# A four-batch decoder layer: the second batch's state-space part moved beside the first batch's scores, with the passes rotated to match

## The diff under test

The loop is written out. The second batch's whole state-space part is put between the steps of the first batch's scores, all 16 heads. Each of two passes then takes queries, maxima and scores of batch b, the experts of b-1, and the state-space part of b+1, from projections to the output norm. The third batch-pair keeps scores and experts only. Waits are on constants; the per-batch copy `scb` goes; `q32`, `ecs`, `clow` and `x1bo` get buffers of their own; the second batch's state-space part uses other PSUM banks. Some of the set-up (key and query weights' high parts) moves from ScalarE to VectorE, and its place in the order changes.

```diff
-        ecs = pr[0:NS, 0, 0:NH, :]
-        clow = pr[0:NS, 0, NH, :]
-        q32 = dd
-        x1bo = res[0]
+        SUM_ROWS = ((M[2], F[1]), (M[2], Y))
+        X_TURNED = ((F[3], M[2]), (M[2], Y))
...
-        AT_COLUMNS, AT_GATE, AT_NORM, AT_QUERY, AT_MAX, AT_SPLIT, AT_ROWS, AT_SCORE = (
-            range(0, 2), range(2, 4), range(4, 6), range(6, 8), range(8, 10), range(10, 11), range(11, 12),
-            range(12, 16))
+        AT_COLUMNS, AT_QUERY, AT_MAX, AT_SPLIT, AT_ROWS, AT_SCORE, AT_STATES, AT_GATE, AT_NORM = (
+            range(0, 1), range(1, 2), range(2, 4), range(4, 5), range(5, 6), range(6, 10), range(10, 12),
+            range(12, 14), range(14, 16))
...
+            def second_batch_beside_first():
+                pe.wait_ge(su["high_x"], 1)
+                pe.wait_ge(su["low_x"], 1)
+                project_x(1)
+                x1_columns(0)
+                sums(1)
...
+                queries(0)
+                project_z(1)
+                ends(1)
+                token_scores(0, 0)
+                token_scores(0, 1)
+                sums_as_rows(1, 0)
+                token_scores(0, 2)
+                sums_as_rows(1, 1)
+                token_scores(0, 3)
+                maxima_as_rows(0)
+                x_by_tokens(1, 0)
+                for h in range(0, 4):
+                    scores(0, h)
+                x_by_tokens(1, 1)
+                products(1)
...
+                attention_out(0)
+            def queries_and_maxima(b, m):
+                columns(m)
+                x1_columns(b)
...
+                logits(m)
+                units(m, AT_COLUMNS)
+                queries(b)
+                units(m, AT_QUERY)
...
+            def scores_and_next(b, m):
+                n = b + 1
+                project_x(n)
+                for h in range(HA // 2, HA):
+                    scores(b, h)
...
+                project_z(n)
+                attention_out(b)
+                x_by_tokens(n, 0)
+                b_by_tokens(n)
+                products(n)
+                x_by_tokens(n, 1)
+                updates(n)
+                reach(pe, "gz_r", n, NH)
+                units(m, AT_STATES)
+                outputs(n)
+                units(m, AT_GATE)
+                project_out(n)
+                units(m, AT_NORM)
+                experts_end(m)
+            def last_scores(b, m):
+                for h in range(HA // 2, HA):
+                    scores(b, h)
+                    units(m, at_last_score(h))
...
+                values(b, G - 1)
+                units(m, AT_NORM)
+                experts_end(m)
+                attention_out(b)
...
-            with pe.Fori(1, NB) as b:
-                front(b, b - 1)
-            second_half(NB - 1, None)
-            attention_out(NB - 1)
+            first_batch()
+            second_batch_beside_first()
+            for b in range(1, NB - 1):
+                queries_and_maxima(b, b - 1)
+                scores_and_next(b, b - 1)
+            queries_and_maxima(NB - 1, NB - 2)
+            last_scores(NB - 1, NB - 2)
             columns(NB - 1)
...
+                masked_products(1)
+                states(1)
+                low_experts()
+                gated(1)
+                add_tokens(1)
+                divide(0)
+                normalise(0, 1, x1)
+                add_attention(0)
+                normalise(1, 0, res[1])
...
+                units(m, AT_NORM[1:])
+                statistics(2, m)
+                normalise(2, m, res[2])
...
+                low_columns(m)
+                x1_low(b)
+                units(m, AT_COLUMNS)
```

More of the change, by code:

```diff
@@ L217, in decoder_kernel, with reach, sums_ready @@
         done = {n: sem(n) for n in counts}
[L219 to L231, removed]
+        def reach(eng, name, b, k):
+            if b >= 0 and k > 0:
+                eng.wait_ge(done[name], counts[name] * b + k)
+        def sums_ready(eng, b):
+            eng.wait_ge(su["end_exp"], 1 if b == 0 else 2)
         def row(b):
-            return bass.ds(b * L, L)
+            return slice(b * L, (b + 1) * L)
         PARTS = (slice(0, 1), slice(1, NB))
@@ L302, in _ @@
             lower_c(0)
[L303 to L311, removed]
+            load_tokens(1)
+            lower_c(1)
+            load_tokens(2)
+            for m in range(NB - 2):
+                lower_c(m + 2)
+                if m + 3 < NB:
+                    load_tokens(m + 3)
+                store(m)
+            for m in range(NB - 2, NB):
+                store(m)
             sp.wait_ge(stored, 16 * NB)
@@ L461, in b_by_tokens, with products, updates @@
                 mm.then_inc(done["btT"], 1)
+            def products(b):
+                pe.wait_ge(c_low, 16 * (b + 1))
+                if b == BESIDE:
+                    reach(pe, "gz_r", b, 2)
+                for c in range(NT):
+                    mm = pe.matmul(bank(GDOT, b)[:, c * P:(c + 1) * P], xs[0:NS, 2, c * P:(c + 1) * P],
+                                   clow[:, c * P:(c + 1) * P], start=True, stop=True)
+                mm.then_inc(done["gdot"], 1)
+            def updates(b):
+                reach(pe, "bw_r", b, 6)
+                reach(pe, "xtok_r", b, 2)
+                for h in range(NH):
+                    for c in range(NT - 1):
+                        mm = pe.matmul(bank(UPDATE, b)[h][0:NS, c * P:(c + 1) * P], bw[:, h, c, :],
+                                       xtok(h, c), start=True, stop=True)
+                    mm.then_inc(done["upd"], 1)
@@ new lines, in outputs @@
+            def outputs(b):
+                for h in range(NH):
+                    reach(pe, "m_r", b, 2 if b == BESIDE else h + 1)
+                    for c in range(NT):
+                        pe.matmul(bank(YDOT, b)[h][:, c * P:(c + 1) * P], xtok(h, c), dd[:, h, c * P:(c + 1) * P],
+                                  start=(c == 0), stop=False)
+                for h in range(NH):
+                    reach(pe, "csd_r", b, h + 1)
+                    reach(pe, "s_r", b, 6)
+                    for c in range(1, NT):
+                        mm = pe.matmul(bank(YDOT, b)[h][:, c * P:(c + 1) * P], st[:, h, c - 1, :],
+                                       ecs[:, h, c * P:(c + 1) * P], start=False, stop=(c == NT - 1))
+                    mm.then_inc(done["ydot"], 1)
@@ new lines, in project_out, with x1_columns @@
+            def project_out(b):
+                reach(pe, "yg_r", b, 2)
+                for t in range(NT):
+                    for h in range(NH):
+                        mm = pe.matmul(bank(WOUT, b)[:, t * D:(t + 1) * D], y1[:, h, t * P:(t + 1) * P],
+                                       wout[:, h, :], start=(h == 0), stop=(h == NH - 1))
+                mm.then_inc(done["wout_d"], 1)
+            def x1_columns(b):
+                reach(pe, "norm0", b, 4)
+                for t in range(NT):
+                    mm = pe.transpose(F[3][:, t * P:(t + 1) * P], x1[:, t, :], ident)
+                mm.then_inc(done["x1T"], 1)
@@ new lines, in queries, with token_scores @@
+            def queries(b):
+                reach(pe, "x1h", b, 1)
+                reach(pe, "x1l", b, 1)
+                for g in range(G):
+                    if b == 0 and g == 2:
+                        pe.wait_ge(su["val_in"], 1)
+                    split3(F[g][:, :], wqH[:, g * P:(g + 1) * P], wqL[:, g * P:(g + 1) * P],
+                           x1H[:, :], x1L[:, :], done["qdot"])
+            def token_scores(b, t):
+                if t == 0:
+                    reach(pe, "copies", b, 4)
+                for g in range(G):
+                    i = t * G + g
+                    if t == 0:
+                        reach(pe, "qst_r", b, g + 1)
+                    else:
+                        reach(pe, "tmax", b, i - 3)
+                    pe.matmul(F[g][:, 0:J * S], qst[:, g, t * P:(t + 1) * P],
+                              kst[:, J * g:J * g + J, :].rearrange("p j s -> p (j s)"),
+                              start=True, stop=True).then_inc(done["tsc"], 1)
@@ new lines, in first_batch @@
+            def first_batch():
+                pe.wait_ge(ld_w, 16)
+                steps(0)
+                pe.wait_ge(su["high"], 3)
+                pe.wait_ge(su["low"], 3)
+                project_x(0)
+                project_z(0, (0,))
+                sums(0)
+                project_z(0, (1,))
+                ends(0)
+                pe.wait_ge(su["zero"], 5)
+                pe.wait_ge(su["sel"], 1)
+                for h in range(NH):
+                    sums_as_rows(0, h)
+                x_by_tokens(0, 0)
+                products(0)
+                x_by_tokens(0, 1)
+                b_by_tokens(0)
+                updates(0)
+                outputs(0)
+                keys()
+                steps(1)
+                pe.wait_ge(ld_late, 80)
+                project_out(0)
+                values_in()
@@ new lines, in second_batch_beside_first @@
```

(286 more changed lines are left out.)

627 lines of the change are left out of this document (205 added, 422 removed).

## The computation

```python
x = layernorm(x + state_space(x))       # project to z, x, B, C; 4-tap convolution; silu; scan; gate by silu(z); W_out
x = layernorm(x + attention(x, ctx))    # 16 heads of 8, 77 keys; softmax(q k / sqrt(8)) v; Wo
x = layernorm(x + experts(x))           # 8 experts, all computed, weighted by the top two of the router

def experts(x):
    p = softmax(x @ router_w.T)
    top_w, top_e = top_k(p, 2)
    c = sum(one_hot(top_e, 8) * (top_w / sum(top_w)))
    return sum((silu(x @ w1[e].T) * (x @ v1[e].T)) @ w2[e] * c[:, e] for e in range(8))
```

## Baseline

| | us |
|---|---|
| median of 3 runs (lowest, highest) | 429.75 (429.61, 431.14) |
| the profiled execution's own time | 430.36 |
| its span | 428.6 |
| TensorE busy (share, granted clock of full speed) | 357.5 (83%, 0.892) |
| VectorE busy | 287.1 (67%) |
| ScalarE busy | 200.4 (47%) |
| GpSimd busy | 105.1 (25%) |

### Its profile

One profiled execution on the slowest core, in us unless ns is written; L12 is line 12 of the kernel. 1 busy time (PEld: TensorE's weight loads), 2 busy tenths in 40 slices (PEclk: granted clock), 3 DMA queues, 4 the chain that ended last, 5 costly groups with the idle time before them and its releaser, 6 DMA issues.

```text
span 428.6 us, 6449 instructions
## 1 busy us (share of the span) xinstructions
PE 357.5 (83%) x1988; PEld 270.0 (63%) x1988; DVE 287.1 (67%) x678; ACT 200.4 (47%) x466; POOL 105.1 (25%) x125
## 2 busy tenths in 40 slices
PE   4676887994998999976989999859989998399981
PEld 3566753453887777345877775448877772278871
DVE  3867585598688952788988653986979523565652
ACT  4758124773136355792155567751263554024441
POOL 6130440117013212235041213170132122102223
PEclk9858667997699999996999999987999999659996
DMA  8700000000000000100000000100000000000000
GB/s 277 307 2 1 24 0 0 2 12 3 0 2 2 2 0 2 43 19 0 0 0 0 0 0 0 61 0 0 0 0 0 0 0 24 1 2 0 2 0 24
DMA packets 3880, 8.69 MB, mean 20 GB/s; under 512 B 715, under 2 KB 1432, under 8 KB 3480
## 3 DMA queue, kind: packets, MB, share of 16 engines
q1 hardware_dynamic: 3864, 8.49, 5.6%
HBM read 6.92 MB, written 1.05 MB: 19 GB/s over the span
## 4 chain that ended last, share of the span: by engine, by line
PE 47%; DVE 29%; issue 9%; ACT 6%; POOL 4%; DMA 1%; DVEq 1%; POOLq 0%; ACTq 0%; SPq 0%
PE moe_y L388 9%; DVE smax L1146 6%; PE moe L372 5%; PE moe L376 5%; PE moe L373 5%; DVE res L1018 3%; DVE rsum L1173 2%; DVE acc L1023 2%; PE front L467 2%; PE front L477 2%; PE front L468 2%; DVE stage L991 2%; PE front L536 2%; POOL rstd L1328 2%; DVE bst L1009 2%
## 5 line engine op out<-in xcount | busy, mean ns | idle before, releaser
L1306 POOL TENSOR_TENSOR res<-stage,res 128x512 f32<-128x512 f32 x32 | 41.0, 1281 | 136.6 <-ACT stage L698 136.6
L704 ACT ACTIVATE stage<-moe 128x512 f32<-128x512 f32 x64 | 38.5, 602 | 73.8 <-PE moe L376 72.0
L388 PEld LDWEIGHTS moe_y<-w2s,stage 128*128 128x128 f32 x512 | 65.4, 191 | 11.8 <-ACT stage L698 7.5
L991 DVE SCALAR_TENSOR_TENSOR stage<-stage,moe 128x512 f32<-128x512 f32 x64 | 43.8, 684 | 41.9 <-ACT stage L704 41.7
L388 PE MATMUL moe_y<-w2s,stage 128*128 128x128 f32 x512 | 68.0, 277 | 1.9 <-ACT stage L698 1.9
L372 PE MATMUL moe<-x2H,w1H 128*128 128x512 f32 x128 | 57.3, 447 | 0.8 <-ACT x2H L719 0.7
L698 ACT ACTIVATE stage<-moe_y,lg 128x128 f32<-128x128 f32 x128 | 36.6, 368 | 42.4 <-PE moe_y L388 32.6
L373 PE MATMUL moe<-x2H,w1L 128*128 128x512 f32 x128 | 53.5, 418 | 0.0
L376 PE MATMUL moe<-x2L,w1H 128*128 128x512 f32 x128 | 53.4, 417 | 0.1
L996 DVE TENSOR_TENSOR stage<-stage,moe 128x512 f32<-128x512 f32 x64 | 44.0, 688 | 9.2 <-DVE stage L991 6.9
L741 ACT ACTIVATE pr<-front 77x512 f32<-77x512 f32 x64 | 34.9, 594 | 12.9 <-PE front L468 12.7
(11 more groups left out here) (200 smaller groups left out, 614.4 us busy)
## 6 DMA issues: line engine op xcount, KB each, us to landing
stage<-w SPq DMA_DIRECT2D x1, 1024.0 KB, 6.1
stage<-v SPq DMA_DIRECT2D x1, 1024.0 KB, 8.1
w2s<-w SPq DMA_DIRECT2D x1, 1024.0 KB, 10.1
xt<-x_tok SPq DMA_DIRECT2D x4, 256.0 KB, 3.1
out<-res SPq DMA_DIRECT2D x4, 256.0 KB, 2.5
xf<-x_feat SPq DMA_DIRECT2D x1, 768.0 KB, 5.8
pr<-xs SPq DMA_DIRECT2D x4, 128.0 KB, 2.2
gz<-w_in SPq DMA_DIRECT2D x1, 321.0 KB, 2.9
```

The source lines that it names most:

```text
L388: mm = pe.matmul(Y[:, t * D:(t + 1) * D], mt_h[:, u % 3, t * P:(t + 1) * P], w2s[:, u, :], start=(u % FC == 0 and t == 0), stop=(u % FC == ...
L704: act.activation(mt_u[:, u % 2, :], M[2 * u % 3][:, :], ACT.Tanh).then_inc(done["tanh_m"], 1)
L991: dve.scalar_tensor_tensor(mt_u[:, u % 2, :], mt_u[:, u % 2, :], 1.0, a[:, :], ALU.add, ALU.mult).then_inc(done["moe_u"], 1)
L1306: pool.tensor_tensor(res[2][:, :, :], ye[:, e % 2, :].rearrange("p (t d) -> p t d", t=NT), res[1 if e == 0 else 2][:, :, :], ALU.add).then ...
```

## Measured

Slower: a run takes 10.0% more time than it did.

The changed kernel takes 473.5 us (median of 4 runs, 472.9 to 473.94) against 430.31 us before: ratio 1.1002, 95% interval 1.0972 to 1.1033. It is 10% slower.

The account below looks back on a forecast made before the run. The prediction took TensorE to set the time wherever experts run, with only idle time and clock to gain. 116 + 180 + 75 + 54 gave 425 us, leaned to 424 for a warmer clock; range 407 to 437 us.

Parts of the forecast that it names:

- a warmer one: Granted TensorE clock over the whole kernel: expected warmer, so the forecast leaned from the sum of 425 us to 424.
- First experts at 116 us: Start of the first batch's experts: moves from 108 to about 116 us, with more work in VectorE's program order.
- Two passes of 90 us: The two full passes: 90 us each against 92 before, since waits on constants save a little; 180 us together.
- wait of 4.6 us for the columns: In the passes: this wait goes, but most returns at the new border, where VectorE first finishes the old experts.
- 4 x 0.61 us: VectorE's normalisation of the old experts at the new border, ahead of splitting the columns: priced at 4 x 0.61 us.
- Last scores at 75 us: Last scores beside experts: 82 us busy less 12 and 5, plus 3 of waits and some 8 of attention chain.
- the end at 54 us: From the last experts to the end of the kernel: stays 54 us.
- The way to slower: VectorE's order holds the second stage back to 124 us, passes still 92: 437 us; slower given 0.24.

## Looking back

### Why the prediction was wrong

The prediction gave 424 us, 6 us less than before, as 116 us to the first experts, 180 us for two passes, 75 us for the last scores and 54 us to the end. Measured by the same marks, the first matmul of each batch's experts, the changed kernel has 135.4, 200.9, 80.7 and 54.7 us.

**The main cause.** The rotation puts pieces of two or three batches beside each other in VectorE's one list, and VectorE takes them in order. Where a piece that is not ready, or not urgent, stands ahead of one that TensorE needs, TensorE waits: its idle time rose from 71.1 to 104.9 us. That is 34 of the 43 us lost; the granted clock fell from 0.892 to 0.861, where the prediction leaned to a warmer one, and the same matmuls took 9.3 us longer. With three such pieces moved (the experts' low weights, the attention's normalisation ahead of the gate, the statistics of the layer norm behind the old batch's experts) the kernel took 454.9 us instead of 473.5, and its clock was 0.895. So 18.6 of the 43 us hang on these places in the list and on what follows from them, some 2 us of it in the opening, which varies by itself. The rest was not brought back by moving pieces.

**First experts at 116 us: the step that failed most.** The prediction added 8 us to the 108 before, without a sum for them. It counted what VectorE had to do in the second stage (first batch's scores, now with the second batch's state-space part between them), and not what it would stand and wait for. VectorE waited 11.5 us for ScalarE to prepare the experts' weights, subtracted for 5.0 us, and only then made the outputs that TensorE's list had in the middle of the first batch's scores; TensorE stood for 8.4 us. With that preparation alone moved to where both engines idle, the kernel took 461.9 us, 11.6 less, and the stage shrank from 80.7 to 69.6 us. The moved piece stood in the change, one line between the states and the gated outputs. The set-up used to run at the end of VectorE's list for the first batch; the prediction gave its new place no term.

With it gone the stage is still 16 us longer than the 53.9 before. 7 of these are matrix work, TensorE's busy time (47.8 us against 41.0): the second batch's output part used to run later (before, its three groups of matmuls on TensorE took 2.3, 1.6 and 2.0 us in the first pass). The other 9 are idle time (21.8 us against 12.9). With the convolution taps of the second batch cut to one column, 6.0 us of VectorE's work, the stage got 2.2 to 4.3 us shorter, by which of two kernels it is compared with. So VectorE's load has a share in these 9 us, and what the rest is stays open.

**Two passes of 90 us: wrong.** They took 98.5 and 102.4 us, with TensorE busy 84.7 and 84.5 us, against the 82 of the prediction, and idle 14 and 18, against 8. The prediction said that TensorE's wait of 4.6 us for the columns (the normalised attention result that it turns for the experts) goes and mostly returns at the border between passes. The wait did not go. TensorE's next units need the next batch's gate, and VectorE does the gate behind the same normalisation (4.28 us), so it stayed under another name; the wait at the border (4.06 us) came on top. But neither is a price that can be taken off. With the gate ahead of the normalisation the passes got 1.6 and 4.0 us shorter, since in the first of them TensorE waited 3.17 us a little further on. With the statistics moved past the border they got no shorter in the run that was traced. In the old order seven units of the experts (a unit is a sixteenth of a batch's experts) lay between the columns and the queries and covered the router's and the queries' steps on VectorE. In the new one a single unit does.

The prediction also priced the normalisation at 4 x 0.61 us, a mean. Before, the four instructions ahead of the first columns took 4.03 us of VectorE's time, so they were most of the 4.62 us that TensorE waited; in the changed kernel the same four, ahead of the gate, took 5.25 us, and those at the border 1.98 us. What sets these apart is told in the last section.

**Last scores at 75 us, the end at 54 us.** The last scores took 81 us. TensorE's busy time in them, 65.5 us, is what the prediction's sum has (82 less 12 less 5); its idle time is 15.3 us and not the 11 that were added for waits and the attention chain, with the same 4.06 us at the head. The end was right within 1 us.

**The way to slower** that the prediction named, VectorE's order holding the second stage back, was the right mechanism; 124 us and a chance of 0.24 were too little, because it had no term for VectorE's waits and the passes were left at 92 us in it.

**What stays open.** With all three moves the kernel is still 25 us over the 430 us before. Between the two traces it is 22.5 us: TensorE is busy 354.9 us instead of 357.5, and idle 96.2 us instead of 71.1. Of the 25 us more of idle time 10 lie in the second stage, 2 and 6 in the passes, 4 in the last scores, the rest in the opening and at the end. That the units' places carry the passes is not shown: no run put the old places back. Two other places for them (together with the router behind the queries) cost 10.7 us, and 8 of these lie in the two stages where the old experts' statistics stand between the maxima; the first pass, which has none there, stayed as long as it was (97.4 and 97.5 us). That the loop is written out is not where the time went, as far as the profile tells: the share of "issue" in the chain that ended last fell from 9% to 4%.

### What to carry to other kernels

When stages of different batches are put side by side, read each in-order engine's list at the new neighbours and ask, for every instruction that waits, who stands behind it and whether they are needed sooner. One-time set-up is the first place to look. A wait in the list is not a price: here the move that took away a wait of 8.4 us gave back 11 us of its stage, and one that took away two waits of 4.3 us gave back 1.6 and 4.0. Count the gain only when nothing else ends at the same place a few us later.

### What the runs showed of the hardware

The subtraction of the experts' low weights (128x2048, two operands in SBUF) took VectorE 2.28 us before, with only a small copy (128x32) on GpSimd beside it. In the changed kernel it took 4.98 us, and GpSimd's own subtraction of the same size, 4.53 us from 103.8 us, lay over its first 2.8 us. With this set-up alone moved early it took 3.67 us, and GpSimd's lay over the first 1.5 us. What it took above 2.28 us, 2.7 and 1.4 us, is close to the time that GpSimd's subtraction still ran. So, as an estimate from these times, VectorE got next to nothing done beside it, while GpSimd lost nothing (4.54 us before, 4.53 and 4.57 in these two).

Four normalisations of 128x128 took 1.10 us with no instruction of GpSimd beside them, 1.98 us with one beside the first of them, and 5.25 us with GpSimd at work from the first to the last, all in the changed kernel:

```profile
124.86 1.10 DVE L1139 TENSOR_SCALAR x<-res,mv,rstd 128x128 f32<-128x128 f32 x4
...
129.16 1.26 POOL L1542 TENSOR_TENSOR x1bo<-x,bo 128x512 f32<-128x512 f32 x1
129.29 1.98 DVE L1139 TENSOR_SCALAR res<-res,mv,rstd 128x128 f32<-128x128 f32 x4 [1.54 <-POOL rstd L1524]
...
198.88 1.26 POOL L1529 TENSOR_TENSOR dd<-dd,con 128x512 f32<-128x512 f32 x1
199.01 5.25 DVE L1139 TENSOR_SCALAR res<-res,mv,rstd 128x128 f32<-128x128 f32 x4 [1.31 <-POOL rstd L1524]
200.10 2.48 POOL L1535 TENSOR_TENSOR ecs<-clow,ecs 64x512 f32<-64x512 f32 x2
202.54 1.25 POOL L1503 TENSOR_TENSOR res<-stage,res 128x512 f32<-128x512 f32 x1
```

A single one has a median of 0.34 us in this kernel and lasted up to 2.52 us. The mean over all of them, 613 ns before and 678 ns in this kernel, hides the two kinds. The Trainium skill, GPSIMD Engine Reference, section Specifications, says that GpSimd shares its SBUF interfaces with VectorE, with contention for VectorE instructions in a 2-port perf mode or with two SBUF inputs. For the subtraction, which has two SBUF inputs, the trace agrees: 2.28 against 4.98 us. The normalisation has one tensor as input, and no run shows in which mode it ran. So work that a rotation brings together on these two engines has a price that neither shows alone.
